# Four gated cross-attention layers: routers and norms moved, gates split before the transpose, weight remainders on another engine

## What was changed

- The gate vector's load counts on `in_l0` instead of `in_first`, and is issued ahead of the first feed-forward's weights.
- In layer 0's last quarter the first router (half 0) is computed: its matmuls before the last projections, its VectorE steps before the last residual addition. `up(1)` and the gates' transpose follow.
- The other half's norm (slot 1) and router run inside `ffn0(0)`'s loop, the router in one piece at tile 4 on VectorE.
- Gates are split in three bf16 parts before the transpose (four bf16 matmuls, 48 rows), and ScalarE copies them out of PSUM; before, an f32 transpose and five VectorE steps.
- The weights' low parts are made by VectorE: one pass of 2304 columns in layer 0, six of 1024 in attention 0 and eight in attention 1. ScalarE's roundings of the last weights are spread differently.
- The shift selector is made by ScalarE in layer 0 instead of by VectorE in `ffn0`.
- In `ffn1` and `ffn3` the router's VectorE steps are spread between tiles, and gates are spread one or two tiles later. The fourth layer's second router is issued before the last two products of the first half. Where a block follows slot 3 or 7, bank 6 counts as free from the last gate copy (`gbc_ready`) instead of from the mark in `add_sum`.
- The next norm's scaling comes before the last expert's output in `ffn1`.

The core of the diff (twelve leading blanks are cut):

```diff
 columns(l0_sb, l0, cw["wqrep"][0], cw["woff"][0]).then_inc(in_l0, 16)
+sp.dma_start(g_raw[:, :], g8).then_inc(in_l0, 16)
 sp.dma_start(f0_sb[:, :], f0).then_inc(in_f0, 16)
-sp.dma_start(g_raw[:, :], g8).then_inc(in_first, 16)
...
 def bank6_free(s, b):

-    if (s, b) != (0, 0):
-        pe.wait_ge(*out_read.after(s if b else s - 1, 1 - b))
+    prior = (s, 0) if b else (s - 1, 1)
+    if prior[0] in (3, 7):
+        pe.wait_ge(*gbc_ready.after(prior[0] // 4, prior[1], 7))
+    elif s or b:
+        pe.wait_ge(*out_read.after(*prior))
...
     m = U - 2 * NK
     l0_scores(Q - 1)
     norm_center(1, 0)
+    tokens(Q - 1)
     project(m)
     spread(m + 2)
-    tokens(Q - 1)
     project(m + 1)
     spread(m + 3)
+    norm_var(1, 0)
+    weights_back(Q - 1)
     project(m + 2)
     spread(m + 4)
-    weights_back(Q - 1)
-    norm_var(1, 0)
     project(m + 3)
+    for k in range(NK - 1):
+        spread(U - NK + k)
     project(m + 4)
-    m = U - NK
-    for k in range(NK - 1):
-        spread(m + k)
-    project(m)
-    spread(m + 4)
+    pe.wait_ge(in_f0, 16)
+    router(0, 1, 0, 4, F0("rw"), None)
+    project(U - NK)
+    spread(U - 1)
     for k in range(1, NK):
-        project(m + k)
+        project(U - NK + k)

 def layer0():
...
 def transpose_gates(r, b, bank):
-    ne = GATES[r][0]
+
     pe.wait_ge(*gate_ready.after(r, b))
     for t in range(NT):
-        last = E.transpose(PSQ[bank][0:ne, t * 128:(t + 1) * 128], gates_of(r, b)[:, t, 0:ne], C("ident"))
+        last = E.matmul(PSQ[bank][0:48, t * 128:(t + 1) * 128], gate_st[:, t, :, :].rearrange("p a e -> p (a e)"),
+                        ident_bf[:, :], start=True, stop=True)
     last.then_inc(gT_done.sem, 1)
...
 def ffn0(b):
-    if b == 0:
-        pe.wait_ge(in_f0, 16)
-        pe.wait_ge(*weights0_lo.after(0))
-        router(0, 1, 0, 4, F0("rw"), None)
-        norm_center(1, 1)
-    else:
-        bank6_free(1, 1)
-
...
+    if b == 0:
+        pe.wait_ge(*weights0_lo.after(0))
     pe.wait_ge(*xn_split.after(0, b))
     up(0)
+    up(1)
+    transpose_gates(0, b, 4)
     if b == 0:
-        norm_var(1, 1)
-    up(1)
-    if b == 0:
-        router(0, 1, 1, 4, F0("rw"), None)
-        pe.wait_ge(*lg_shift.after(0, 1))
-    transpose_gates(0, b, 4)
+        norm_center(1, 1)
     kv_project(0, b)
     for j in range(2, 9):
         up(j)
...
             kv_spread(0, b)
         gate_rows(j - 1)
         if j == 2:
+            bank6_free(1, b)
             down(0)
+            if b == 0:
+                norm_var(1, 1)
         if j >= 4:
             down(j - 3)
+        if b == 0 and j == 6:
+            router(0, 1, 1, 4, F0("rw"), None)
         if b and j == 4:
             norm_center(2, 0)
         if b and j == 7:
...

     if (b, n) == (0, 0):
         pe.wait_ge(in_f1, 16)
-        pe.wait_ge(*weights1_lo.after(2))
+        pe.wait_ge(*weights1_lo.after(5))
     if n == 0:
...
 def ffn3(b):
     if b == 0:
         pe.wait_ge(in_f3, 16)
-    router(2, 7, b, 6, F3("rw"), R("gb"))
-    if b:
-        pe.wait_ge(*yg_ready.after(1, b - 1, 7))
+    if b == 0:
+        router(2, 7, b, 6, F3("rw"), R("gb"))
...
     down(29)
+    if b == 0:
+        router(2, 7, 1, 6, F3("rw"), R("gb"))
     down(30)
     down(31)
...
+    link(A.activation(sel_shift, C("keys").unsqueeze(1).broadcast_to([128, H, M]), ACT.Copy))
+    A.activation(sel_shift[0:48], C("id16")[0:48, :].unsqueeze(2).broadcast_to([48, H, M]), ACT.Copy)
+    softmax(Q - 1)
     norm_square(1, 0)
     norm_rstd(1, 0)
+    router(0, 0)
...
+def gate_rows(r, b, bank):
+    act.wait_ge(*gT_done.after(r, b))
+    A.activation(gst[:, :], PSQ[bank][0:48, :], ACT.Copy).then_inc(gst_ready.sem, 1)
+
 def spread_gate(r, b, e):
     act.wait_ge(*gb_done.after(r - 1, b, e))
     A.activation(gbc[:, e, :], PSQ[6], ACT.Copy).then_inc(gbc_ready.sem, 1)

 def ffn0(b):
-    if b == 0:
-        router(0, 0)
-        norm_square(1, 1)
-        norm_rstd(1, 1)
-        router(0, 1)
     for j in range(9):
+        if j == 1:
+            gate_rows(0, b, 4)
         if j == 2:
             kv_prepare(0, b)
+        if b == 0 and j == 2:
+            norm_square(1, 1)
+        if b == 0 and j == 5:
+            norm_rstd(1, 1, tables=True)
+            router(0, 1)
         act.wait_ge(*up0_done.after(b, j))
         if j >= 5:
             act.wait_ge(*hg_ready.after(b, j - 5))
...
-    dve.wait_ge(in_first, 32)
+    dve.wait_ge(in_first, 16)
...
     q, m = Q - 1, U - 2 * NK
     dve.wait_ge(*gates_tanh.after(0))
     add_branch(0, 0, L0("bo"))
+    weigh(m)
     l0_scores(q)
-    weigh(m)
+    weigh(m + 1)
     l0_shift(q)
-    weigh(m + 1)
+    weigh(m + 2)
     l0_softmax(q)
-    weigh(m + 2)
     weigh(m + 3)
     l0_weights(q)
     weigh(m + 4)
-    for k in range(NK - 1):
-        weigh(U - NK + k)
+    weigh(U - NK)
+    weigh(U - NK + 1)
     norm_scale(1, 0)
+    weigh(U - NK + 2)
+    weigh(U - NK + 3)
+    router(0, 0, 4, (0,))
     weigh(U - 1)
+    link(V.tensor_scalar(just_under, C("tie"), -(2.0 ** -24), 1.0, ALU.mult, ALU.add))
+    router(0, 0, 4, (1, 2, 4))
+    gate_parts(0, 0)

 def layer0():
     fold_weights()
...
+def weights0_rest():
+    dve.wait_ge(*weights0_hi.after(0))
+    w = f0_sb[:, 16:16 + 2304]
+    V.tensor_tensor(w, w, f0_hi[:, :], ALU.subtract).then_inc(weights0_lo.sem, 1)
+
+def weights1_rest(i):
+    dve.wait_ge(*weights1_hi.after(i // 2))
+    w = f1_sb[:, 8 + 1024 * i:8 + 1024 * (i + 1)]
+    V.tensor_tensor(w, w, f1_hi[:, 1024 * i:1024 * (i + 1)], ALU.subtract).then_inc(weights1_lo.sem, 1)
+
+def weights3_rest(i):
+    dve.wait_ge(*weights3_hi.after(i // 2))
+    w = f3w[:, 1024 * i:1024 * (i + 1)]
+    V.tensor_tensor(w, w, f3_hi[:, 1024 * i:1024 * (i + 1)], ALU.subtract).then_inc(weights3_lo.sem, 1)
+
+def weights_rest(a, first, end):
+    for i in range(first, end):
+        if a == 0:
+            weights1_rest(i)
+        else:
+            weights3_rest(i)

...
     maxima_parts(a, 1)
+    if a < 2:
+        weights_rest(a, 0, 2 + a)
     normalise(a, 0)
     add_branch(s, 0, AW[a]("bo"), relu=a == 1)
+    if a < 2:
+        weights_rest(a, 2 + a, 6 + 2 * a)
...
-def gate_parts(r, b, bank):
+    link(V.tensor_tensor(gate[:, :, 0:8], one, p, ALU.mult))
+
+def gate_parts(r, b):

     ne = GATES[r][0]
-    dve.wait_ge(*gT_done.after(r, b))
-    link(V.tensor_copy(gst[0:ne, :], PSQ[bank][0:ne, :]))
-    link(V.tensor_tensor(gr1[0:ne, :], PSQ[bank][0:ne, :], gst[0:ne, :], ALU.subtract))
-    link(V.tensor_copy(glo[0:ne, :], gr1[0:ne, :]))
-    V.tensor_copy(gst[32:32 + ne, :], glo[0:ne, :])
-    V.tensor_tensor(gst[64:64 + ne, :], gr1[0:ne, :], glo[0:ne, :], ALU.subtract
-                    ).then_inc(gst_ready.sem, 1)
+    ga, left = gates_of(r, b)[:, :, 0:ne], s64[:, 0, 0:NT * ne].rearrange("p (t e) -> p t e", t=NT)
+    if (r, b) != (0, 0):
+        dve.wait_ge(*gT_done.after(*((r, 0) if b else (r - 1, B - 1))))
+    link(V.tensor_copy(gate_st[:, :, 0, 0:ne], ga))
+    link(V.tensor_tensor(left, ga, gate_st[:, :, 0, 0:ne], ALU.subtract))
+    link(V.tensor_copy(gate_st[:, :, 1, 0:ne], left))
+    V.tensor_tensor(gate_st[:, :, 2, 0:ne], left, gate_st[:, :, 1, 0:ne], ALU.subtract
+                    ).then_inc(gate_ready.sem, 1)

 def expert_out(r, b, e, done, bias):
...
-    if b == 0:
-
-        link(V.tensor_scalar(just_under, C("tie"), -(2.0 ** -24), 1.0, ALU.mult, ALU.add))
-        router(0, 0, 4, (0,))
-        router(0, 0, 4, (1,))
-        norm_scale(1, 1)
-        router(0, 0, 4, (2,))
-        router(0, 1, 4, (0,))
-        router(0, 0, 4, (3, 4))
-    gate_parts(0, b, 4)
...
+        if b == 0 and j == 3:
+            norm_scale(1, 1)
+        if b == 0 and j == 4:
+            pads()
+            ffn2_scales()
+            router(0, 1, 4, (0, 1, 2, 4))
+            gate_parts(0, 1)
...
 def ffn1(b):
-    router(1, b, 6)
+    router(1, b, 6, (0,))
...
+            router(1, b, 6, (1, 2))
             kv_rest(1, b)
         if n == 1:
-            gate_parts(1, b, 6)
+            router(1, b, 6, (4,))
+            gate_parts(1, b)
...
```

More of the change, by code:

```diff
@@ L238, in bass_flamingo_gated_layers_kernel @@
         base[0], at[0] = l0_sb, 0
-        sel0 = piece(16 * 64, bf16)[0:96].rearrange("p (e c) -> p e c", e=16)
-        sel1 = piece(8 * 128, bf16)[0:96].rearrange("p (e c) -> p e c", e=8)
+        sel0 = piece(16 * 64, bf16)[0:48].rearrange("p (e c) -> p e c", e=16)
+        sel1 = piece(8 * 128, bf16)[0:48].rearrange("p (e c) -> p e c", e=8)
         sel_qh = piece(512, bf16)
@@ L243, in bass_flamingo_gated_layers_kernel @@
         sel_kl = sb("sel_kl", [128, 512], bf16)[:, :]
-        gst = sb("gst", [96, T], bf16)
+        gst = sb("gst", [48, T], bf16)
         refl = sb("refl", [128, 8])
@@ L258, in bass_flamingo_gated_layers_kernel @@
         padT = sb("padT", [M, B])
-        glo = sb("glo", [16, T], bf16)
+        gate_st = sb("gate_st", [128, NT, 3, 16], bf16)
         lg = sb("lg", [128, 5, NT, 16])
@@ L300, in bass_flamingo_gated_layers_kernel @@
```

(103 more changed lines are left out.)

23 lines of the change are left out of this document (5 added, 18 removed).

## What the kernel has to compute

```python
for n in range(4):
    x = x + tanh(g_xattn[n]) * xattn[n](layernorm(x), ctx)
    x = x + tanh(g_ffn[n]) * ffn[n](layernorm(x))

# ffn[0]: 2 shared and 16 routed experts of 64, top 4
probs = softmax(xt @ router_w.T)
topk_p, topk_i = top_k(probs, 4)
gate = zeros_like(probs).at[arange(T)[:, None], topk_i].add(topk_p)
up_r = einsum('th,reh->tre', xt, routed_up)
routed = einsum('tre,rhe->th', gelu(up_r) * gate[:, :, None], routed_down)
# ffn[1]: 8 experts of 256, top 2, gates renormalised
y = einsum('tei,ehi->teh', silu(x @ w1) * (x @ w3), w2)
out = einsum('te,teh->th', expert_w, y)
# ffn[2]: dense with a quantised piecewise-linear gelu
# ffn[3]: 8 experts of 512 with relu, top 2, each with a capacity in slots
```

## The kernel as it stood

| what | us |
| --- | --- |
| profiled execution | 678.55 |
| its span in the trace | 676.4 |
| TensorE busy in the span | 555.1 (82%) |
| VectorE busy | 408.7 (60%) |
| ScalarE busy | 291.2 (43%) |
| GpSimd busy | 112.8 (17%) |

### Its profile

One profiled execution on the slowest core, in us unless ns is written; L12 is line 12 of the kernel. 1 busy time (PEld: TensorE's weight loads), 2 busy tenths in 40 slices (PEclk: granted clock), 3 DMA queues, 4 the chain that ended last, 5 costly groups with the idle time before them and its releaser, 6 DMA issues.

```text
span 676.4 us, 7888 instructions
## 1 busy us (share of the span) xinstructions
PE 555.1 (82%) x2918; PEld 232.3 (34%) x2944; DVE 408.7 (60%) x728; ACT 291.2 (43%) x499; POOL 112.8 (17%) x101
## 2 busy tenths in 40 slices
PE   5979998867858999897996489663688797998996
PEld 2323443433324433343331223221133234444442
DVE  1587777689754322857766551689554415765775
ACT  2443411132624444444444436687334352652552
POOL 4200000103360000244354700000000000122023
PEclk9799999969968999898998599866779795997999
DMA  5298650192000000000000000000000000000000
GB/s 171 62 225 199 159 147 1 39 398 100 1 28 0 1 1 1 0 2 0 1 0 1 0 1 0 0 1 0 0 1 0 1 1 0 1 0 16 0 1 16
DMA packets 6198, 26.71 MB, mean 39 GB/s; under 512 B 1354, under 2 KB 2922, under 8 KB 4178
## 3 DMA queue, kind: packets, MB, share of 16 engines
q1 hardware_dynamic: 6162, 26.22, 13.5%
HBM read 25.53 MB, written 0.69 MB: 39 GB/s over the span
## 4 chain that ended last, share of the span: by engine, by line
PE 56%; DVE 22%; issue 10%; DMA 4%; POOL 3%; ACT 3%; SPq 1%; DVEq 0%; POOLq 0%; ACTq 0%
PE ps L573 6%; PE ps L575 6%; PE ps L574 6%; PE ps L919 4%; PE ps L929 3%; PE ps L671 3%; PE ps L920 3%; PE ps L932 3%; DVE early L1993 3%; PE ps L731 2%; DMA work<-i_rows 2%; PE ps L587 2%; POOL work L1636 2%; PE ps L841 1%; PE ps L869 1%
## 5 line engine op out<-in xcount | busy, mean ns | idle before, releaser
L1722 DVE TENSOR_TENSOR work<-work 128x512 bf16<-128x512 f32 x96 | 74.9, 789 | 43.6 <-ACT work L1578 23.8
L1578 ACT ACTIVATE work<-ps,f_sb 128x512 f32<-128x512 f32 x64 | 43.7, 686 | 41.8 <-PE ps L575 41.8
L1993 DVE TENSOR_REDUCE early<-ps 128x4 f32<-128x308 f32 x96 | 40.2, 475 | 25.3 <-PE ps L877 18.5
L1636 POOL TENSOR_TENSOR work<-work 128x512 bf16<-128x512 f32 x24 | 25.0, 1040 | 163.1 <-DVE work L2217 124.7
L573 PE MATMUL ps<-xn,arena 128*128 128x512 bf16 x124 | 50.1, 404 | 0.7 <-issue 0.2
L574 PE MATMUL ps<-xn_lo,arena 128*128 128x512 bf16 x125 | 49.6, 397 | 0.8 <-issue 0.7
L575 PE MATMUL ps<-xn,arena 128*128 128x512 bf16 x123 | 49.6, 404 | 0.2
L1684 POOL TENSOR_TENSOR work<-work 128x512 f32<-128x512 f32 x28 | 39.3, 1403 | 52.5 <-DVE work L2158 51.7
L1432 ACT ACTIVATE work<-ps 77x512 f32<-77x512 f32 x64 | 34.4, 588 | 28.7 <-PE ps L920 28.7
L671 PE MATMUL ps<-work,early 78*32 78x512 bf16 x640 | 41.6, 380 | 3.9 <-DVE work L1814 3.4
L919 PE MATMUL ps<-work,early 128*77 128x512 bf16 x96 | 40.2, 419 | 2.9 <-ACT work L1421 2.7
(11 more groups left out here) (334 smaller groups left out, 1110.0 us busy)
## 6 DMA issues: line engine op xcount, KB each, us to landing
work<-i_rows SPq DMA_DIRECT2D x20, 640.0 KB, 5.3
arena<-f3big SPq DMA_DIRECT2D x1, 4096.0 KB, 23.9
arena<-f SPq DMA_DIRECT2D x1, 3076.0 KB, 12.9
f_sb<-f SPq DMA_DIRECT2D x1, 1160.0 KB, 8.7
arena<-att SPq DMA_DIRECT2D x1, 772.5 KB, 4.3
early<-f SPq DMA_DIRECT2D x1, 514.5 KB, 14.2
x<-xT SPq DMA_DIRECT2D x2, 256.0 KB, 3.5
outT<-x SPq DMA_DIRECT2D x2, 256.0 KB, 2.0
```

Of the source, the lines that this page charges most:

```text
L1578: A.activation(hid2[:, n % 4, :], PSQ[n % 4], ACT.Relu, bias=F3("b1")[:, n:n + 1]).then_inc(relu3.sem, 1)
L1636: P.tensor_tensor(out, src, high(src), ALU.subtract).then_inc(sem, 1)
L1722: ins = V.tensor_tensor(out, src, high(src), ALU.subtract)
L1993: V.tensor_reduce(nmx[:, b, t, HG * g:HG * g + HG], score_bank(b, u)[:, 0:HG * M].rearrange("p (h m) -> p h m", h=HG), AX.X, ALU.max, nega ...
```

## Expected

TensorE, busy 555 of 676 us, was taken to wait for VectorE where the change acts. Gains of 3.5 + 4 + 7 + 5 + 2.5 + 1 = 23 us, less 3, gave 660.5 us, range 650 to 670.

## Timing with the edit

Change in run time: -0.56%.

The changed kernel takes 678.03 us (median of 20 executions), the kernel before 679.99 us; the ratio is 0.9944, 95% interval 0.9916 to 0.9971. It is faster by about half a per cent where 3% was forecast. The executions of the changed kernel lie in two groups: four from 668.8 to 672.5 us, with a mean granted clock of 0.90, and sixteen from 677.6 to 680.1 us, with 0.89. The profiled one is of the first group: 668.81 us, span 666.7 us.

The account below looks back on a forecast made before the run.

Parts of the forecast that it names:

- sum of 23: Whole kernel: gains of 3.5 at the start, 4 and 7 in attentions, 5 block ends, 2.5 routers, 1 first feed-forward, in us.
- The earlier load of the gate vector: Start of layer 0: with the load on another semaphore, first normalisation and positions come earlier; 3.5 us counted of 5.57 idle.
- GpSimd's contention with VectorE: Attentions: weight passes moved from GpSimd to VectorE stop slowing its steps; about 4 us in the first, 7 in the second.
- The longest TensorE wait, 9.5 us: TensorE's longest wait for a small VectorE step slowed by GpSimd's weight passes, 9.5 us before the change.
- Block ends: Next router and query projection wait for the last gate copy instead of a memset; 5 us counted of 9.1.
- Routers split between tiles: Router steps spread between tiles of the loop shorten the wait for the one-hots; 2.5 us counted of 3.9.
- First feed-forward, gates 5 earlier, 4 given back: Router in the tail brings gates 5 us earlier; the other half's norm and router block in the loop costs 4; net 1.
- some reappears as other waits, so I take off 3: Last step of the sum: 3 us deducted from the 23 us gain for waits that turn up elsewhere.

## Afterwards

### Why the prediction missed

Forecast were 660.5 us and 650 to 670; measured were 678.03. (The forecast's terms, taken off the 680.66 us before, give 660.7.) Time was won from waits, nearly as much as forecast. What took it back were side effects of two pieces that the forecast had treated as free.

**Main cause, first part: the clock at the first gather.** The first layer's gather is a run of 640 matmuls that read one-hot matrices, and VectorE makes these. The forecast took the first layer's weight pass, moved from GpSimd to VectorE, for a move that takes time from nobody; it stood in none of its terms. The pass takes 2.56 us on VectorE right ahead of the first one-hot, and TensorE stands idle 2.37 us instead of 0.87 before the gather. With this pass alone back on GpSimd the gap was 0.87 us again. Behind the gap of 2.37 us the granted clock is 0.5 (1.2 GHz): until 43 us in both traces of the changed kernel, until about 59 and 62 us in traces of two variants with the same start (one with the passes of the second and fourth layer on GpSimd, one with 96 selector rows, of which below). From the gather's start to the next norm it took 75.4 us before the change, 79.0 us after it, and 87 to 89 us in those two traces. With twenty instead of eight filler matmuls (they only keep TensorE busy) in the gap the clock stayed at 2.4 GHz, and the kernel took 664.87 us in one group of times. That is 4 us less than the changed kernel's faster group and 13 less than its slower one (medians 664.87 and 675.03 in the same job). No trace of the changed kernel itself fell in its slower group; that the group has the longer stretch rests on those two traces, both of executions in the upper group of their own kernel (669.25 and 681.02 us), and on its mean clock of 0.89. The Trainium skill, page TensorE: Matmul & The Clock Gate, section Why this matters for your kernels, warns of idle gaps between bursts of matmuls, of lengths above the one here, because the clock drops behind them. Here it dropped behind the shorter gap of 2.37 us, and the measurement decides.

**Main cause, second part: 48 rows instead of 96.** A gate is spread over the features by a selector matmul, and there are 48 of these. The forecast counted the new gate split and transpose as a shorter chain and did not look at the selector matmuls that read the result. They now contract over 48 rows, and each cost 0.2 us more, since its own weight load and the next no longer ran under the matmul before. With the rows padded with zeros to 96, the trace from the first layer's norm matmul to the end was 8.6 us shorter, and like executions were 8.6 to 10 us faster. The Trainium skill, page TensorE: Matmul & The Clock Gate, section Step-by-step: what each phase is for, says that a weight load is pulled ahead of running matmuls where row groups do not conflict or the load goes to the background weights. In the trace the load for 96 rows starts 0.22 us ahead of its matmul, the one for 48 rows 0.01 us. The Trainium skill, same page, section Why this matters for your kernels, says that a single matmul of 32 rows takes as long as one of 128. The trace agrees for 48 rows against 96 (387 ns against 379); the price is in the neighbours' steps.

With both repaired the kernel took 653.52 us, 24.5 us below the changed kernel and 26 below the one before. The forecast's sum of 23 was near that, but by luck: its terms were wrong both ways. The table cuts the spans of three traces, in us, where the first half's norm matmul of a stage starts. An attention's row so holds the end of the feed-forward before it, and with it one of the three block ends.

| stretch | before | changed | both repaired | forecast gain |
| --- | --- | --- | --- | --- |
| start to the first feed-forward's norm | 111.6 | 108.0 | 103.2 | 3.5 |
| to the second layer's norm | 63.4 | 63.0 | 60.6 | 1 |
| the first two dense attentions | 153.4 | 141.6 | 137.2 | 11 |
| second and fourth feed-forward | 219.4 | 225.3 | 219.6 | 7.5 |
| the rest | 128.6 | 128.8 | 128.3 | 0 |

- *The earlier load of the gate vector, 3.5 us.* Undersized: the gather starts 7.2 us earlier, and with the load put back behind the first feed-forward's weights the kernel took 685.42 us, 7.4 more. The index transfers did not hold it up.
- *GpSimd's contention with VectorE, 4 and 7 us.* The mechanism is right: 2.07 us per small step became 0.22. The size was about double: with these passes on GpSimd again the kernel took 3 to 6 us more (4.8 by the trace behind the first layer's norm matmul). The two attentions gained 11.8 us all the same, with other pieces of the change in them. The longest TensorE wait, 9.5 us, was taken nearly whole as gain. 2.3 us of it stay, and the clock falls there with or without it: it is 0.51 from 372 to 386 us before the change and from 360 to 374 after it.
- *Block ends, 5 us.* The waits for the memset that marks the experts' sum as added are gone (9.1 us). But where the second attention's query projection had waited 3.2 us, 2.7 us are left: 0.5 for the norm and 2.2 at the next norm's matmul, which starts as VectorE's residual addition ends. No run took this piece alone.
- *Routers split between tiles, 2.5 us.* In the fourth layer's first half the wait for the one-hots fell from 3.9 to 1.5 us; in the second half a new one of 2.7 us appeared, and 5.1 us of new waits stand at the second layer's first products. Block ends and routers together gave next to nothing: the second and fourth feed-forward take 219.6 us with both repairs, 218.0 with 96 rows alone, and 219.4 before the change.
- *First feed-forward, gates 5 earlier, 4 given back.* The gates' transpose came 9.2 us earlier beyond the start's gain. ScalarE then stood idle 4.9 us for VectorE's part of the other half's router, loaded a table (1.28 us), and TensorE waited 5.0 us for the gelu behind it. With this and slower stretches the net was 0.4 for a forecast 1.

The failed step is the last one of the sum, "some reappears as other waits, so I take off 3", and with it the zero that the weight pass and the 48 rows had in it. TensorE's idle time did shrink by 17.6 us in the trace. What came back was not in its waits but in its busy time, which rose by 7.9 us for the same matmuls. In the trace with the gate vector's load put back, which has the longer stretch at 1.2 GHz, it rose by 24.5 us (579.6 against 555.1).

Open stays why the low clock lasts to 43 us in one execution and to 62 in another, and when it falls at all: in the kernel before, gaps of 0.87, 1.12 and 1.40 us at the gather passed at 2.4 GHz. With the first layer's pass back on GpSimd they were 0.87, 0.39, 1.12 and 1.86 us, and the clock fell behind the last.

### What to carry to other kernels

When a change fills or shifts work, compare TensorE's busy time for the same matmuls as well as its idle time: a rise means clock or exposed weight loads, and neither stands in a list of waits. Before a small pass is put on an engine "with slack", look whether it stands ahead of the first piece of a long TensorE stage; an idle gap of 2.37 us there cost 4 us in some traces and 12 to 14 us in others. Before the contraction of a matmul inside a stream of full-height ones is shrunk, lay the start-to-start steps around it side by side: zeros in the spare rows can be the faster form. And compare a forecast with the measured time stretch by stretch: here the sum came out near what the repaired kernel gained, while terms of 7.5 us had given next to nothing.

### What the runs showed of the hardware

- A bf16 matmul with 48 contraction rows and 512 columns, between matmuls of 128 rows, made the step before it and its own 0.32 us instead of 0.22; with 96 rows there was no such cost. This held for the 48 selector matmuls of the traces; other row counts were not measured.
- Behind one idle gap of 2.37 us TensorE ran at 1.2 GHz although it was busy almost without a break: 12.00 of 12 us in both windows from 36 to 60 us of one variant's trace. The stretch ended near 43 us in two traces of the changed kernel and near 59 and 62 us in traces of two variants, which took 8 to 10 us more for the first layer. The kernel's executions fall in two groups 9 to 10 us apart; that this stretch splits them is likely and not shown, as no trace of the changed kernel's upper group was taken.
- GpSimd's two-input f32 passes slowed VectorE's 128x64 steps in SBUF from 0.2 to 2.0 us, casts as much as subtractions. The Trainium skill, page GPSIMD Engine Reference, section Specifications, says that the SBUF interfaces are shared with VectorE; the trace agrees. VectorE's maxima, which read PSUM, were not slowed: in the kernel before, ten of them from 367.57 us on, most of them beside the passes, took 3.94 us together; in the changed kernel eight of them without a pass beside them took 3.18 us, as many per us.
